# Four pair sums moved to the end of the even step, with a third sum buffer and an earlier quarter load

### Which function is being tuned?

```python
xn = layernorm(x)                      # x: (4, 4096, 1024)
x = x + attention(xn) + ffn(xn)        # 16 heads; all on the same xn

def ffn(x):                            # 1024 -> 4096 -> 4096 -> 4096 -> 1024
    h = silu(tlin(x, w1_w, w1_s)) * tlin(x, w2_w, w2_s)
    h = gelu(tlin(h, h1_w, h1_s))      # exact gelu
    h = gelu(tlin(h, h2_w, h2_s))
    return tlin(h, w3_w, w3_s)         # tlin = (x @ w.T) * s, w ternary
```

### Which lines change?

The four `pair_sum` calls ran in the odd step (three at its start, the fourth after `half_sum` 3 and 4); now all four run in the even step ahead of its last `combine`, and the fourth writes a new buffer Y3 in place of Y2. Both halves of `half_sum` 2 for the next step also go ahead of that `combine`, in every step; in odd steps `take_small(J, 4)` and `finish_odd` go behind the differences, and in even steps `last_difference` goes behind `half_sum` 3 and 4. The load of quarter 22 for the next even step becomes the first load of the odd step. The 2 KB of Y3 come from the memory kept for DMA descriptors, 2048 bytes in place of 4096.

```diff
--- before.py
+++ after.py
@@ -34,7 +34,7 @@
 VOFF = [sum(NP - P0[k] for k in range(kt)) * 130 for kt in range(NKT)]
 PAIR_ORDER = [7, 0, 6, 1, 5, 2, 4, 3]
 
-BASE = 4224
+BASE = 2176
 XN_AT, XIN_AT, V_AT, K_AT, Q_AT, TAB_AT = 0, 65536, 81920, 116256, 150048, 182816
 DYN_AT = 186624
 
@@ -192,7 +192,7 @@
 
 
 def build_nc():
-    nc = bass.Bass("TRN2", target_bir_lowering=False, dynamic_dma_scratch_size=4096)
+    nc = bass.Bass("TRN2", target_bir_lowering=False, dynamic_dma_scratch_size=2048)
     es = ExitStack()
 
     xk = nc.dram_tensor("xk", [NKT, 128, E], F32, kind="ExternalInput").ap()
@@ -209,7 +209,7 @@
     h1_d = nc.dram_tensor("h1_d", [2 * NCAST, 128, 32, 128], BF16, kind="Internal").ap()
     w3_d = nc.dram_tensor("w3_d", [8, 128, 32, 128], BF16, kind="Internal").ap()
 
-    nc.alloc_sbuf_tensor("arena", [128, 112512], BF16)
+    nc.alloc_sbuf_tensor("arena", [128, 113536], BF16)
 
     def sb(name, shape, dt, at):
         return nc.alloc_sbuf_tensor_at(name, shape, dt, offset=BASE + at).ap()
@@ -263,6 +263,7 @@
     X1 = sb("X1", [128, 16, 128], BF16, X_AT)
     X2 = sb("X2", [128, 16, 128], BF16, X_AT + 4096)
     Y1, Y2 = [sb(f"Y{i + 1}", [128, 8, 128], BF16, DYN_AT + 26016 + 2048 * i) for i in range(2)]
+    Y3 = sb("Y3", [128, 8, 128], BF16, DYN_AT + 38336)
     VB = sb("VB", [128, 3 * 1368], BF16, DYN_AT + 30112)
     VV = [{h: VB[:, 1368 * i:1368 * i + 8 * h].rearrange("p (c n) -> p c n", n=h) for h in (171, 170)} for i in range(3)]
     RB = sb("RB", [128, 4 * 342], F32, DYN_AT)
@@ -619,7 +620,7 @@
             b11, b12, b21, b22 = quarters(J)
             v2, v3, v4 = derived(J)
             we, wo = QW["22"]
-            w = (we[:, 8:16, :], we[:, 0:8, :], Y2, Y1, Y2, wo[:, 0:8, :], wo[:, 8:16, :])[i]
+            w = (we[:, 8:16, :], we[:, 0:8, :], Y2, Y1, Y3, wo[:, 0:8, :], wo[:, 8:16, :])[i]
             v = (b21, b11, v2, b12, b22, v3, v4)[i]
             if i == 0:
                 arrived(e, "22", J)
@@ -1069,7 +1070,7 @@
                 e.tensor_tensor(wo[:, 0:8, :], we[:, 0:8, :], wo[:, 0:8, :], ALU.subtract).then_inc(s_ys, 1)
             elif k == 1:
                 if m:
-                    e.wait_ge(s_pq, 7 * m - 2)
+                    e.wait_ge(s_pq, 7 * m - 4)
                 e.wait_ge(s_ys, 4 * m + 1)
                 e.tensor_tensor(Y2[:, :, :], wo[:, 8:16, :], wo[:, 0:8, :], ALU.subtract).then_inc(s_ys, 1)
             elif k == 2:
@@ -1078,8 +1079,10 @@
                 e.wait_ge(s_ys, 4 * m + 2)
                 e.tensor_tensor(Y1[:, :, :], Y2[:, :, :], we[:, 0:8, :], ALU.add).then_inc(s_ys, 1)
             else:
-                e.wait_ge(s_pq, 7 * m + 3)
-                e.tensor_tensor(Y2[:, :, :], we[:, 8:16, :], Y2[:, :, :], ALU.subtract).then_inc(s_ys, 1)
+                if m:
+                    e.wait_ge(s_pq, 7 * m - 2)
+                e.wait_ge(s_ys, 4 * m + 2)
+                e.tensor_tensor(Y3[:, :, :], we[:, 8:16, :], Y2[:, :, :], ALU.subtract).then_inc(s_ys, 1)
 
         def value_sum(J, k):
             p, y, j = LAYERS[J]
@@ -1155,19 +1158,14 @@
                 extra_all = extra
             elif y < 2:
                 extra_all = iter(())
-            if odd:
-                for k in range(3):
-                    pair_sum(J, k)
-            elif J:
-                last_difference(J - 1)
             e.wait_ge(s_p1, J + 1)
             result_used(J, "c11")
             combine(J, c11, p1, 1, ALU.add)
             for k in (3, 4):
                 for h in range(2):
                     half_sum(J, k, h)
-            if odd:
-                pair_sum(J, 3)
+            if J and not odd:
+                last_difference(J - 1)
             if j:
                 some(2)
             if j == 0:
@@ -1197,14 +1195,14 @@
                 last_difference(J - 1)
             else:
                 take_small(J, 0)
-            half_sum(J + 1, 1, 0)
-            half_sum(J + 1, 1, 1)
+            for k in (1, 2):
+                for h in range(2):
+                    half_sum(J + 1, k, h)
+            if not odd:
+                for k in range(4):
+                    pair_sum(J + 1, k)
             e.wait_ge(s_cm, c + U4 + 1)
             combine(J, c12, c12, 5, ALU.add)
-            if odd:
-                take_small(J, 4)
-                finish_odd(J)
-            half_sum(J + 1, 2, 0)
             if y < 2:
                 d = 3 * HCNT[J]
                 h11, h12, h22 = [R[x][:, 0:n] for x in ("c11", "c12", "c22")]
@@ -1218,8 +1216,10 @@
                 e.tensor_tensor(into["t1"][:, j, 0:n], h12, h11, ALU.subtract).then_inc(s_df, 1)
                 e.wait_ge(s_df, d + 1)
                 e.tensor_tensor(t2, t3, h11, ALU.add).then_inc(s_df, 1)
-            half_sum(J + 1, 2, 1)
-            if not odd:
+            if odd:
+                take_small(J, 4)
+                finish_odd(J)
+            else:
                 take_small(J, 1)
             if j == 0:
                 value_sum(J, 2)
@@ -1415,6 +1415,10 @@
         for J, (p, y, j) in enumerate(LAYERS):
             wide = J + 2 < NJ and not narrow(J + 2)
             odd = J % 2 == 1
+            if odd and J + 1 < NJ and not narrow(J + 1):
+                e.wait_ge(s_ys, 4 * (J // 2) + 4)
+                e.wait_ge(s_pq, 7 * (J // 2) + 2)
+                load_quarter("22", J + 1)
             if wide:
                 e.wait_ge(s_pr, 6 * J + 1)
                 e.wait_ge(s_sm, 8 * J + 6)
@@ -1422,10 +1426,6 @@
             if y == 2 and p == 2:
                 e.wait_ge(s_ac, 3 * J + 1)
                 store_one(J, "c11")
-            if odd and J + 1 < NJ and not narrow(J + 1):
-                e.wait_ge(s_ys, 4 * (J // 2) + 4)
-                e.wait_ge(s_pq, 7 * (J // 2) + 2)
-                load_quarter("22", J + 1)
             if odd:
                 store_late(J - 1)
             if wide:
@@ -1527,14 +1527,14 @@
         for J in range(NJ):
             soon = J + 2 < NJ and narrow(J + 2)
             odd = J % 2 == 1
+            if odd and J + 1 < NJ and narrow(J + 1):
+                e.wait_ge(s_ys, 4 * (J // 2) + 4)
+                e.wait_ge(s_pq, 7 * (J // 2) + 2)
+                load_narrow_quarter("22", J + 1)
             if soon:
                 e.wait_ge(s_pr, 6 * J + 1)
                 e.wait_ge(s_sm, 8 * J + 6)
                 load_narrow_quarter("11", J + 2)
-            if odd and J + 1 < NJ and narrow(J + 1):
-                e.wait_ge(s_ys, 4 * (J // 2) + 4)
-                e.wait_ge(s_pq, 7 * (J // 2) + 2)
-                load_narrow_quarter("22", J + 1)
             if soon:
                 e.wait_ge(s_pr, 6 * J + 4)
                 load_narrow_quarter("21", J + 2)
```

### What did one profiled run look like?

One profiled execution on the slowest core, in us unless ns is written; L12 is line 12 of the kernel. 1 busy time (PEld: TensorE's weight loads), 2 busy tenths in 40 slices (PEclk: granted clock), 3 DMA queues, 4 the chain that ended last, 5 costly groups with the idle time before them and its releaser, 6 DMA issues.

```text
span 2877.4 us, 63592 instructions; the slowest of 8 cores (2848.5 to 2877.4 us)
## 1 busy us (share of the span) xinstructions
PE 2698.7 (94%) x21304; PEld 1665.1 (58%) x21444; DVE 1884.2 (65%) x3508; ACT 1171.3 (41%) x1877; POOL 689.0 (24%) x792
## 2 busy tenths in 40 slices
PE   6999999999999889989998899999999999999998
PEld 3544444444444466666666566666666666666666
DVE  5636666666664566666666766666666866666675
ACT  3426777777777223323232132323332233323331
POOL 2323655565553311111110011111110011111101
PEclk9999999999999999999999999999999999999999
DMA  8492354444556979888898877777777877677766
GB/s 184 121 165 43 61 75 66 73 68 67 69 70 134 176 125 139 136 132 132 137 139 209 144 118 119 128 116 131 124 126 198 160 127 125 118 119 128 128 134 98
DMA packets 154009, 349.75 MB, mean 122 GB/s; under 512 B 48992, under 2 KB 71648, under 8 KB 153568
## 3 DMA queue, kind: packets, MB, share of 16 engines
q0 software_dynamic: 80080, 245.40, 55.7%
q1 hardware_dynamic: 71312, 89.11, 12.8%
q10 hardware_dynamic: 2304, 11.17, 1.1%
HBM read 530.68 MB, written 56.62 MB: 204 GB/s over the span
## 4 chain that ended last, share of the span: by engine, by line
PE 62%; DVE 13%; DMA 13%; issue 8%; ACT 4%; DVEq 1%; POOL 0%; ACTq 0%; POOLq 0%; SPq 0%
PE PS L613 29%; PE PS L476 14%; DMA W<-h2sl 5%; PE PS L528 5%; PE PS L659 4%; PE PS L547 4%; DMA W<-h1sl 3%; DVE W L1032 2%; PE PS L454 2%; DVE ROWB L1043 2%; PE PS L435 2%; DVE X L1030 2%; DMA W<-h_d 1%; ACT ROWB L744 1%; PE PS L425 1%
## 5 line engine op out<-in xcount | busy, mean ns | idle before, releaser
L730 ACT ACTIVATE eT<-PS 128x1024 bf16<-128x1024 f32 (+1 forms) x496 | 472.1, 1005 | 168.9 <-PE PS L528 167.8
L744 ACT ACTIVATE ROWB<-ROWB,cv 128x342 f32<-128x342 f32 (+1 forms) x288 | 167.1, 580 | 789.5 <-DVE ROWB L1043 789.5
L613 PE MATMUL PS<-Ah,W 128*128 128x342 bf16 (+1 forms) x2688 | 416.9, 310 | 11.8 <-ACT Ah L757 11.8
L613 PE MATMUL PS<-Bh,W 128*128 128x342 bf16 (+1 forms) x2496 | 386.2, 310 | 12.0 <-ACT Bh L757 12.0
L613 PEld LDWEIGHTS PS<-Ah,W 128*128 128x128 bf16 x2688 | 260.7, 98 | 136.3 <-issue 12.7
L613 PEld LDWEIGHTS PS<-Bh,W 128*128 128x128 bf16 x2496 | 241.6, 98 | 126.7 <-issue 12.9
L613 PE MATMUL PS<-At,X 128*128 128x342 bf16 (+1 forms) x1792 | 281.1, 308 | 9.4 <-DVE X L1030 9.3
L1043 DVE TENSOR_TENSOR ROWB<-RB,PS 128x342 f32<-128x342 f32 (+1 forms) x306 | 147.0, 507 | 215.1 <-PE PS L613 211.5
L1367 POOL DMA_DIRECT2D W<-h2sl x192 | 101.5, 528 | 724.3 <-DVE W L1032 335.0
L613 PE MATMUL PS<-Bt,X 128*128 128x342 bf16 (+1 forms) x1664 | 261.6, 309 | 13.6 <-DVE X L1030 13.6
L547 PEld LDWEIGHTS PS<-V,eT 128*128 128x128 bf16 x3888 | 185.0, 98 | 118.1 <-issue 4.8
(11 more groups left out here) (165 smaller groups left out, 4136.3 us busy)
## 6 DMA issues: line engine op xcount, KB each, us to landing
W<-h2sl POOLq DMA_DIRECT2D x192, 512.0 KB, 6.9
W<-h1sl POOLq DMA_DIRECT2D x156, 512.0 KB, 7.1
W<-w_d SPq DMA_DIRECT2D x48, 512.0 KB, 6.2
xin<-xk SPq DMA_DIRECT2D x32, 512.0 KB, 7.7
WG<-w POOLq DMA_DIRECT2D x32, 512.0 KB, 7.9
W<-h_d SPq DMA_DIRECT2D x24, 512.0 KB, 9.7
out<-AC POOLq DMA_DIRECT2D x32, 256.0 KB, 22.4
w_d<-w3sl POOLq DMA_DIRECT2D x32, 256.0 KB, 9.3
```

Source lines behind the costliest of these rows:

```text
L613: t = e.matmul(BK[r][:, 0:n], w[:, c, :], ops[BIG[r]][:, c, 0:n], start=(c == 0), stop=(c == 15))
L730: e.activation(eT[u % 4][:, 0:w], PS2[M_OF[u] % 2][:, 0:w], AF.Exp, scale=0.125).then_inc(s_exp, 1)
L744: e.activation(R_[:, 0:n], R_[:, 0:n], AF.Gelu, bias=0.0, scale=cv[:, c0:c0 + 1]).then_inc(s_ac, 1)
```

### How fast was the old version?

| | |
|---|---|
| time, median of 3 | 2883.55 us (2881.58 to 2934.51) |
| profiled execution | 2879.01 us, span 2877.4 us on its slowest core (core 4) |
| cores | 2848.5 to 2877.4 us |
| busy, of the span | PE 94%, DVE 65%, ACT 41%, POOL 24% |
| chain that ended last | PE 62%, DVE 13%, DMA 13%, issue 8%, ACT 4% |
| PE from 950 to 2877 us | waits: DVE L1032 34.8 us, DVE L1074 27.9 us, DVE L1030 22.9 us, ACT L757 23.8 us |

### Faster or slower?

The kernel now needs 1.6% more time.

The changed kernel takes 2922.74 us, against 2882.57 us for the kernel before in the same rounds: the ratio is 1.0155, 95% interval 1.0135 to 1.0175, or 45 us more. The two medians lie only 40 us apart because they are over all runs, while the ratio leaves out those in which the cores of one die ran at a lower granted clock and longer.

A forecast was written before the change was run, and what follows sets the result against it. The prediction took TensorE to bound the three passes, losing time at seams between steps where it waits for VectorE. 2884 + 63 - 25 = 2922 us, taken as 2916 because VectorE's gaps may hide some delay; range 2865 to 2943.

The forecast's parts named there:

- the main mechanism: Seam from even to odd step: four sums ahead of the take of small product 1 delay it and small product 2.
- the forecast of 1.5 us in each of 42 pairs, +63 us: Odd steps: the take starts near 1967.8, small product 2 1.5 us later than today; 42 pairs, +63 us.
- The six pairs that begin a layer: Odd steps at layer starts: today's value sums already delay the product as much, so 6 of 54 pairs are left out.
- The opposite case of the forecast: Both even-step waits vanish (-58 us), the take costs about 0.8 us a pair (+34 us): 2860 us; no chance of its own.
- the forecast that of 57.7 us of waits 30 stay and 25 are given back: Even steps: X waits go, about 0.6 us of W wait stays in some 48 steps; about 25 us gained.
- The sum of my own rows: Whole kernel: 2884 us plus 63 for odd steps, less 25 for even steps, 2922 us.
- 6 us for gaps of VectorE: Whole kernel: VectorE's gaps may hide some of the delay, so 2916 us was taken in place of 2922.

### Why was the prediction right, and what it missed?

The forecast was 2916 us (2865 to 2943), a little slower; the kernel took 2922.74 us, 1.0155 times the kernel before. The direction, the range and the main mechanism held. One term was missing, two were mis-sized, and that the total came so close is partly luck.

- **The main cause.** Four sums of about 0.7 us each now stand at the end of the even step in VectorE's list. They delay what VectorE does behind them by 2.9 us and more: the last combine and the differences of the outputs, the take of small product 1 out of its PSUM bank (bank 7), and through them ScalarE's casts and copies. TensorE waits 94.1 us a core for that take (mean of eight cores), where it waited nothing. With the four sums alone put back into the odd step the kernel took 2869.2 us beside 2871.66 us for the kernel before (ratio 0.9998), and the wait was gone.
- **Odd steps: the forecast of 1.5 us in each of 42 pairs, +63 us.** The mechanism was right. The common pair waits a little longer, 1.67 to 1.80 us, or 72 us in 42 pairs on core 6. The take came where I put it, 2.9 us later than before; but it ends at 1987.49 and the product starts at 1987.94, 0.45 us where I allowed about 0.1. The six pairs that begin a layer wait 28.9 us for the take on that core, where six waits for the second pair sum took 27.9 us on the slowest core before, so they cost nothing new, as forecast. In time the term was too large: with the sums back the passes were 50 us shorter than in the changed kernel and the kernel some 45 us faster, as it then had 24 us of waits for the second pair sum and 16.6 us of small waits of 0.2 us each, whose cause stays open.
- **What the forecast did not see: the take was only the nearer exit.** With the take moved ahead of the differences and the sums left in place the kernel was as slow (2922.65 us, ratio 1.0167): TensorE waited 80.0 us for ScalarE's copy of the same bank, one small product later. With that copy moved ahead as well, the kernel took 2859.71 us (0.9954 of the kernel before, 0.9936 to 0.9972), although TensorE's waits for the W sum (the weight sum of big product 3) doubled to 55.2 us. So most of the cost was the delay of a chain VectorE - ScalarE - VectorE - ScalarE that hands the bank over twice, and not the 2.75 us of VectorE's work as such. The opposite case of the forecast, a take that costs 0.8 us a pair and an even step without waits, did not come in either half.
- **Even steps: the forecast that of 57.7 us of waits 30 stay and 25 are given back.** TensorE's waits for the X sums (18.4 us, mean of eight cores) vanished; whether the new place of these sums or the earlier load of quarter 22 did it was not tried apart. The waits for the W sum went from 33.4 only to 27.5 us, because it still stood behind a combine that waits for ScalarE's copy of bank 0. With the W sum ahead of that combine these waits were 0 and the passes 31 us shorter. Together with 4.4 us at the starts of layers the waits fell by 28.7 us, about as forecast. In time the gain was less: the kernel with the sums put back, which has all of this gain and the memory cost, took 2869.2 us beside 2885.5 us for the kernel before with the memory cost alone, 16 us, and its small waits of 0.2 us are part of the reason.
- **The term that was missing: the descriptor memory.** The forecast gave the 2 KB no price. The kernel before with only that part of the change took 2885.52 us, 1.0051 times as long (1.0029 to 1.0072), some 15 us. The second of two 1 MB loads at the start is issued at 18.88 us in place of 3.62, and again at 59.48 in place of 37.02, and TensorE waits 14.2 us in place of 3.0 for GpSimd's copies behind them (mean of eight cores). This is before 200 us, far from the passes that I read. On every core the second load goes out 0.26 to 0.36 us after the first has landed. The Trainium skill, page "DMA: Bandwidth & Descriptors", section "SWDGE vs HWDGE vs iDMA", says that GpSimd writes the descriptors of its loads into rings kept in a carve-out of SBUF and that the DMA engines drain them; an issue that comes only when the load before has landed agrees with a ring that the first load fills at half the memory. That the smaller descriptor memory did it, and not the buffers' addresses, which moved with it, rests on these times; the two were not tried apart.
- **How the terms add up.** The kernels give: place of the sums +45 us (from 0.9998 to 1.0155 of the kernel before), memory +15, the even step's gain -16. That this makes +44 beside the +45 measured proves nothing, since the three are differences along one chain of kernels, from the kernel before to the changed one. The independent check is by waits inside the passes: +73 for the odd steps (94.1 less the 20.9 for the second pair sum before) and +2 for ScalarE's copy of bank 7, less 29 for the even ones, is +46 us, and the passes grew by 37.9 us. The sum of my own rows was 2922 us, and I then took off 6 us for gaps of VectorE that might hide the delay; the common pair shows no such hiding. That 2922 us met the measured time is partly luck: the odd steps were over-sized in time by some 18 us and the gain by some 9, and 15 us of memory were left out.
- **The granted clock had no part**: 0.987 to 0.991 on the cores of the changed kernel, 0.988 to 0.992 before. Of the rise of all TensorE waits, 60 us a core (46 after 950 us and 13.5 before), only 47 us are in the mean span; the trace of the kernel before lacks 140 of 21,444 matmul records on its slowest core, which may hide some of its waits. That stays open.

### What carries over to other kernels?

When work moves ahead on an engine with a fixed order, ask not only who needs the moved work but what now stands behind it, and follow that chain through every engine to each place where it hands a bank or buffer back; opening the nearest hand-off alone may change nothing. An engine's total of idle time says little: VectorE was busy 64% and its place in line still cost 45 us. Memory taken from the DMA descriptors had its price where GpSimd issues large transfers close together, long before the stretch that the change is about, so look there too.

### What did the runs show of the hardware that was not expected?

With 2048 bytes for descriptors a 1 MB load that follows another on GpSimd's queue was issued only 15.3 and 18.6 us after the first one's issue had ended, 0.26 to 0.36 us after the first had landed (eight cores, two places), and GpSimd did nothing else meanwhile; with 4096 bytes it followed at once. Before its 32 transfers of 256 KB near 930 to 1010 us GpSimd idled 29.0 us a core in place of 0.8, with no releaser in the profile. The 512 KB loads of the passes show none of it: two of them were issued back to back in 1.14 us with either size, and one issue took 528 to 529 ns with both. So the size in bytes alone does not tell which transfers are held up.
